# Two-layer tower with two mixtures of experts: the pieces' second products behind the next tile, and four smaller edits

## The edit

Five things change.

1. In the last stage, `quad_down` (the pieces' products down) no longer follows `second_product(i)` of its tile directly: it stands behind `first_product(i + 1)`, where tiles that follow no pass have their second product. The passes are at tiles 2, 5, 8, 12, 15, 18, 22 and 25 in place of 1, 5, 9, 13, 17, 21, 25 and 28. The pieces' rows are turned at tile 1, and the weights of a pass are fetched in two or three portions, the first of them one tile later than before, counted from its predecessor.
2. The experts' numbers of tiles and pieces are counted by VectorE, one number to a partition, and packed by one TensorE product with a constant matrix of powers of 16; the GpSimd function that did it is gone. The first gathers, and the second load of gate-up weights, move from router 1 into the last stage.
3. Both routers choose the two experts from the logits with their maximum subtracted, not from the probabilities. The probabilities go to an own tile and are divided by their sum after the mask.
4. The transposed sums of the Chebyshev attention are stored with the column outside and the order m inside.
5. Two tiles of memory are dropped and one is added.

```diff
-PASS_AT = (1, 5, 9, 13, 17, 21, 25, 28)
+PASS_AT = (2, 5, 8, 12, 15, 18, 22, 25)
...
-            nc.scalar.activation(mem.lg[:, :], mem.lg[:, :], ACT.Exp).then_inc(exped, 1)
+            nc.scalar.activation(mem.probs[:, :], mem.lg[:, :], ACT.Exp).then_inc(exped, 1)
...
-            link(nc.vector.tensor_tensor(lg, lg, mem.s16[:, :, None].broadcast_to([P, NT, NE]), ALU.subtract))
-            nc.vector.memset(mem.r2[:, :], 0.0).then_inc(shifted, 1)
-            dve.wait_ge(exped, layer + 1)
-            link(nc.vector.tensor_reduce(mem.s16[:, :], lg, AX.X, ALU.add))
-            link(nc.vector.reciprocal(mem.s16[:, :], mem.s16[:, :]))
-            link(nc.vector.tensor_tensor(lg, lg, mem.s16[:, :, None].broadcast_to([P, NT, NE]), ALU.mult))
+            nc.vector.tensor_tensor(lg, lg, mem.s16[:, :, None].broadcast_to([P, NT, NE]),
+                                    ALU.subtract).then_inc(shifted, 1)
+            dve.wait_ge(shifted, layer + 1)
...
             for k in range(TOP_K):
-                link(nc.vector.tensor_reduce(mem.s16[:, :], src, AX.X, ALU.max))
-                link(nc.vector.tensor_tensor(best, src, mem.s16[:, :, None].broadcast_to([P, NT, NE]), ALU.is_equal))
-                link(nc.vector.tensor_tensor(best, best, const[:, None, K_DOWN:K_DOWN + NE].broadcast_to([P, NT, NE]),
-                                             ALU.mult))
+                if k == 0:
+                    link(nc.vector.scalar_tensor_tensor(best, lg, 0.0, down, ALU.is_equal, ALU.mult))
+                else:
+                    link(nc.vector.tensor_reduce(mem.s16[:, :], left, AX.X, ALU.max))
+                    link(nc.vector.tensor_tensor(best, left, mem.s16[:, :, None].broadcast_to([P, NT, NE]), ALU.is_equal))
+                    link(nc.vector.tensor_tensor(best, best, down, ALU.mult))
...
+            dve.wait_ge(exped, layer + 1)
+            link(nc.vector.tensor_reduce(mem.s16[:, :], probs, AX.X, ALU.add))
             dve.wait_ge(mask_ready, layer + 1)
-            link(nc.vector.tensor_tensor(cw, lg, mask, ALU.mult))
+            link(nc.vector.tensor_tensor(probs, probs, mask, ALU.mult))
+            link(nc.vector.reciprocal(mem.s16[:, :], mem.s16[:, :]))
+            link(nc.vector.tensor_tensor(cw, probs, mem.s16[:, :, None].broadcast_to([P, NT, NE]), ALU.mult))
...
+                link(nc.vector.tensor_scalar(at_unit[whole, :], mem.bases[whole, 0, :], 4.0, unit[whole, :],
+                                             ALU.mult, ALU.is_le), False)
+                link(nc.vector.tensor_scalar(at_unit[piece, :], mem.bases[piece, 1, :], 4.0 * NFULL, unit[piece, :],
+                                             ALU.add, ALU.is_le))
+                nc.vector.tensor_reduce(of_unit[0:64, :], at_unit[0:64, :], AX.X, ALU.add).then_inc(numbered, 1)
...
+                nc.vector.tensor_tensor(mem.tab1[0:1, :], mem.ps[0:1, 4, 0:N_TAB], const[0:1, K_LESS:K_LESS + N_TAB],
+                                        ALU.subtract).then_inc(tab_ready, 1)
...
+                pe.wait_ge(numbered, 1)
+                nc.tensor.matmul(mem.ps[0:1, 4, 0:N_TAB], of_unit[0:64, :], mem.const[0:64, K_PACK:K_PACK + N_TAB],
+                                 start=True, stop=True).then_inc(packed, 1)
...
-            else:
-                number_units(step_counter(pool, unit_step, [0]))
-                pool.wait_ge(rows_out, 32)
-                pool.wait_ge(ids_ready, 2)
-                for j in range(2):
-                    gather_rows(nc, mem, mem.row_ids[:, j:j + 1], layer, j)
...
-                for i in range(2):
-                    load_gate_up(sp, mem, io, tile_expert(nc, sp, word, i), i)
+                load_gate_up(sp, mem, io, tile_expert(nc, sp, word, 0), 0)
...
+            sp.wait_ge(loaded[3], 16)
+            load_gate_up(sp, mem, io, of(1), 1)
             sp.wait_ge(mem.acc_in, 16 * (T // N + 1))
             load_units(0, range(QUARTERS))
...
                 for c in range(1, FT):
-                    late_by = i - 2 - PASS_AT[c - 1]
-                    if 0 <= late_by < 3:
-                        load_units(c, range(4 * late_by, min(4 * late_by + 4, QUARTERS)))
+                    n, late_by = PASS_AT[c] - PASS_AT[c - 1] - 1, i - 3 - PASS_AT[c - 1]
+                    if 0 <= late_by < n:
+                        each = -(-QUARTERS // n)
+                        load_units(c, range(each * late_by, min(each * late_by + each, QUARTERS)))
...
-            for j in (2, 3):
+            for j in range(4):
                 load(j)
...
                 first_product(i)
-                if i >= 1 and i - 1 not in PASS_AT:
+                if i - 1 in PASS_AT:
+                    quad_down(PASS_AT.index(i - 1))
+                elif i >= 1:
                     second_product(i - 1)
-                if i == 0:
-                    for v in range(2):
+                if i == 1:
+                    for v in range(NQUAD):
                         turn_quad_rows(v)
-                if i == 1:
-                    turn_quad_rows(2)
                 if i in PASS_AT:
                     c = PASS_AT.index(i)
                     quad_up(c)
                     second_product(i, lambda: quad_turn(c))
-                    quad_down(c)
...
-    turned_kv = a.take(4 * M * 32).rearrange("p (n m c) -> p n m c", n=4, m=M)
+    turned_kv = a.take(4 * M * 32).rearrange("p (n c m) -> p n c m", n=4, m=M)
...
-                own = turned_kv[:, 2 * b + o, first:M:2, :].rearrange("p x c -> p c x")
+                own = turned_kv[:, 2 * b + o, :, first:M:2]
```

More of the change, by code:

```diff
@@ L98 @@
 K_UNIT = K_SPARE + 2
-K_ALL = K_UNIT + 4 * N_TAB
+K_PACK = K_UNIT + 1
+K_LESS = K_PACK + N_TAB
+K_ALL = K_LESS + N_TAB
 ARENA = 35840
@@ L834, in stage_router @@
         marks_int = a.take(NR1).bitcast(I32)
-        units_at = a.take(4 * N_TAB * 2 * NE)
         assert a.at <= mem.gu_at
@@ L847, in stage_router @@
     else:
-        tab_ready, bases_ready, unit_step = (sem(t + n) for n in ("tab", "bases", "unit_step"))
+        tab_ready, numbered, packed = (sem(t + n) for n in ("tab", "numbered", "packed"))
+        at_unit = a.take(NE)
+        of_unit = a.take(1)
     tile_known, row_known, marked, found_ready, ids_ready, rows_ready, rows_out = mem.search_sems
@@ L851, in stage_router @@
     FOUND = 2
[L853 to L876, removed]
     with nc.Block() as block:
@@ L996, in _ @@
             first = cmp[:, 1, 0:NT]
+            down = const[:, None, K_DOWN:K_DOWN + NE].broadcast_to([P, NT, NE])
             for k in range(TOP_K):
-                src = lg if k == 0 else left
                 sel = mem.mask[:, k, :].rearrange("p (i e) -> p i e", i=NT)
-                link(nc.vector.tensor_reduce(mem.s16[:, :], src, AX.X, ALU.max))
-                link(nc.vector.tensor_tensor(best, src, mem.s16[:, :, None].broadcast_to([P, NT, NE]), ALU.is_equal))
-                link(nc.vector.tensor_tensor(best, best, const[:, None, K_DOWN:K_DOWN + NE].broadcast_to([P, NT, NE]),
-                                             ALU.mult))
+                if k == 0:
[4 more added lines that the diff above has]
+                    link(nc.vector.tensor_tensor(best, best, down, ALU.mult))
                 link(nc.vector.tensor_reduce(first, best, AX.X, ALU.max))
@@ L1006, in _ @@
                 if k == 0:
-                    link(nc.vector.scalar_tensor_tensor(left, sel, -2.0, lg, ALU.mult, ALU.add))
+                    link(nc.vector.scalar_tensor_tensor(left, sel, -3.0e38, lg, ALU.mult, ALU.add))
             mask = mem.mask_bf[:, :].rearrange("p (i e) -> p i e", i=NT)
@@ L1011, in _ @@
             cw = mem.xw[:, :, C_W:C_W + NE]
+            probs = mem.probs[:, :].rearrange("p (i e) -> p i e", i=NT)
+            dve.wait_ge(exped, layer + 1)
+            link(nc.vector.tensor_reduce(mem.s16[:, :], probs, AX.X, ALU.add))
             dve.wait_ge(mask_ready, layer + 1)
-            link(nc.vector.tensor_tensor(cw, lg, mask, ALU.mult))
+            link(nc.vector.tensor_tensor(probs, probs, mask, ALU.mult))
+            link(nc.vector.reciprocal(mem.s16[:, :], mem.s16[:, :]))
+            link(nc.vector.tensor_tensor(cw, probs, mem.s16[:, :, None].broadcast_to([P, NT, NE]), ALU.mult))
             if layer == 1:
@@ L1050, in full_tiles_and_quarters @@
             def full_tiles_and_quarters():
-                full, quarters, whole, rest, count, key, rank, grown, end, shift, parts = (small[:, n, :] for n in range(11))
-                first_unit = mem.units[:, NE:2 * NE]
+                full, quarters, whole, rest, count, key, rank, grown, end, shift, parts, first_unit = (small[:, n, :] for n in range(12))
                 c32 = cmp[:, 1, 0:NE * 4].rearrange("p (e j) -> p e j", e=NE)
@@ L1077, in full_tiles_and_quarters @@
                 link(nc.vector.tensor_tensor(end, mem.bases[:, 0, :], full, ALU.add), False)
-                link(nc.vector.tensor_scalar(first_unit, mem.bases[:, 1, :], 4.0 * NFULL, None, ALU.add))
```

(37 more changed lines are left out.)

## The computation

```
h = embedding(x)                                       # 2 x 1024 x 256
h = h + softmax_attention(layernorm(h))
h = h + experts_0(layernorm(h))                        # 8 experts, top 2, 256 hidden, and a shared one
# layer 1 attention: features T_0..T_10 of clipped q and k, no softmax
kv  = einsum('bhskm,bhsv->bhkmv', cheb(k), v)
out = einsum('bhsdm,bhdmv->bhsv', cheb(q) * beta, kv)
h = h + out @ w_out.T
# layer 1 experts
t = layernorm(h)
probs = softmax(t @ gate_w.T)
topw, sel = top_k(probs, 2); topw = topw / sum(topw)
gate, up = split(t @ gate_up_w[e].T)
h = h + sum over the two experts e of topw * ((up * gelu(gate)) @ down_w[e].T)
```

## Baseline

| | before |
|---|---|
| median of 3 runs | 1331.66 us |
| profiled execution | 1337.73 us, span 1335.9 us |
| TensorE busy | 1203.4 us (90%) |
| VectorE busy | 703.0 us (53%) |
| ScalarE busy | 517.7 us (39%) |
| GpSimd busy | 237.8 us (18%) |
| DMA | 177.26 MB, mean 133 GB/s |
| Chebyshev attention ends, router 1 begins | 842.3 us |
| first matmul of experts 1 | 909.7 us |
| last matmul of experts 1 | 1315.7 us |

### Its profile

The page is one execution under the profiler, slowest core; times in us unless marked ns, Lnnn a source line. Parts: engine busy times, 40 slices in busy tenths (PEclk is TensorE's granted clock), DMA queues, the critical chain, the costliest instruction groups (busy, mean ns, idle before and its releaser), DMA issues. The chain is left out here.

```text
span 1335.9 us, 21998 instructions
## 1 busy us (share of the span) xinstructions
PE 1203.4 (90%) x7628; PEld 696.0 (52%) x7629; DVE 703.0 (53%) x1341; ACT 517.7 (39%) x1031; POOL 237.8 (18%) x264
## 2 busy tenths in 40 slices
PE   3989999999999998799988998936999999999993
PEld 2612333322333245455544432616889889889883
DVE  6787888877888416666657588571211111111120
ACT  1516777766777754133324735311111111111110
POOL 5020000000000002155640000031212212212222
PEclk9958999999999999899998998957999999999997
DMA  4546303311300032322225000639778769769752
GB/s 126 151 127 184 57 3 49 49 25 28 50 2 2 2 108 82 100 77 79 78 72 172 1 2 1 257 100 334 275 245 315 283 231 329 283 226 336 280 161 24
DMA packets 61223, 177.26 MB, mean 133 GB/s; under 512 B 9153, under 2 KB 31105, under 8 KB 55747
## 3 DMA queue, kind: packets, MB, share of 16 engines
q1 hardware_dynamic: 49462, 154.34, 34.7%
q0 software_dynamic: 11664, 21.61, 7.1%
HBM read 153.29 MB, written 23.54 MB: 132 GB/s over the span
## 5 line engine op out<-in xcount | busy, mean ns | idle before, releaser
L586 DVE TENSOR_REDUCE NM<-banks 128x1 f32<-128x1024 f32 x256 | 300.5, 1218 | 64.1 <-PE banks L632 63.3
L566 ACT ACTIVATE arena<-banks 128x512 f32<-128x512 f32 x512 | 266.6, 602 | 102.7 <-PE banks L663 100.7
L1799 PE MATMUL banks<-arena 128*128 128x128 f32 x2048 | 236.5, 277 | 9.5 <-DVE arena L1752 9.5
L1799 PEld LDWEIGHTS banks<-arena 128*128 128x128 f32 x2048 | 233.4, 193 | 11.3 <-ACT arena L1656 11.2
L632 PE MATMUL banks<-arena 96*128 96x512 bf16 x512 | 172.4, 411 | 4.8 <-DMA arena<-qk_parts 2.9
L1752 DVE TENSOR_TENSOR arena<-arena,banks 128x1024 f32<-128x1024 f32 x32 | 39.1, 1221 | 243.3 <-PE banks L1799 243.3
L663 PE MATMUL banks<-arena 99*128 99x512 bf16 x512 | 154.6, 388 | 4.1 <-issue 2.8
L672 PE MATMUL banks<-arena 128*32 128x512 f32 x1024 | 146.4, 612 | 0.0
L1815 PE MATMUL banks<-arena 128*128 x512 | 118.0, 381 | 0.8 <-DVE arena L1734 0.8
L663 PEld LDWEIGHTS banks<-arena 99*128 99x128 bf16 x512 | 40.4, 98 | 132.7 <-DVE NM L586 75.1
L632 PEld LDWEIGHTS banks<-arena 96*128 96x128 bf16 x512 | 49.0, 100 | 112.0 <-ACT arena L566 45.0
(11 more groups left out here) (261 smaller groups left out, 1357.2 us busy)
## 6 DMA issues: line engine op xcount, KB each, us to landing
arena<-in_gu SPq DMA_DIRECT2D x32, 2048.0 KB, 8.6
h<-in_units SPq DMA_DIRECT2D x40, 384.0 KB, 4.9
xw<-in_units SPq DMA_DIRECT2D x40, 384.0 KB, 9.7
arena<-qk_parts SPq DMA_DIRECT2D x96, 128.0 KB, 5.8
arena<-in_dn SPq DMA_DIRECT2D x8, 1024.0 KB, 8.2
qk_parts<-arena SPq DMA_DIRECT2D x16, 384.0 KB, 3.0
arena<-in_w SPq DMA_DIRECT2D x1, 4608.0 KB, 19.0
rows<-xw SPq DMA_DIRECT2D x2, 2176.0 KB, 8.0
```

The lines of the kernel that those rows point to most:

```text
L566: nc.scalar.activation(mem.e[:, u % 4, j * N:(j + 1) * N], mem.ps[:, pair_of(unit_mod(s, qb, u)).start + j, :], ACT.Exp).then_inc(exp_done, 1)
L586: nc.vector.tensor_reduce(mem.NM[:, qb, mb:mb + 1], mem.ps[:, pair, :], AX.XY, ALU.max, negate=True).then_inc(ms_free, 1)
L1799: ins = nc.tensor.matmul(at, mem.gu[:, i % 2, k, f * P:(f + 1) * P], xgT[:, i % 2, k, :], start=(k == 0), stop=(k == KD - 1))
```

## Expected

TensorE was taken to bound the last stage, VectorE's chain the parts around router 1 and the Chebyshev attention. The terms -4.5 - 1 - 8 - 9.5 + 7 - 9.5 = -25.5 gave 1306 us, range 1297 to 1317.

## Measured

The edit cost 0.75% of the run time.

| | before | after |
|---|---|---|
| median | 1332.4 us (6 runs) | 1342.59 us (6 runs, 1337.59 to 1345.08) |
| ratio to before | | 1.0075, 95% interval 1.0053 to 1.0096 |
| profiled execution, its span | 1337.73, 1335.9 us | 1341.41, 1339.6 us |
| TensorE busy | 1203.4 us | 1203.9 us |
| first product of router 0 | 494.9 us | 487.6 us |

The kernel became slower by 0.75%, where a time 25.5 us shorter was forecast. The two profiled executions differ by 3.7 us of span, the medians by 10.2: the attention ahead of router 0, where the diff has nothing, took 7.3 us less in the profiled execution after. So the stages are compared by their lengths and not by their start times. From the start of router 1 to the first matmul of experts 1 it is 67.3 us before and 56.2 after, a gain of 11.1 us. From that matmul to the end of the span it is 426.2 us before and 451.3 after, a loss of 25.1.

The account below looks back on a forecast made before the run.

Parts of the forecast that it names:

- Chebyshev attention: Four assemblies before router 1: the new layout shortens the strided product and its smaller partner, some 1.3 us each: -4.5 us.
- Routers and start: Shorter choice of experts in router 0, -1 us; router 1 and the start of the experts, with earlier gathers, -8 us.
- Waits for VectorE: Last stage, second first product after each pass: the pieces' products down fill eight waits, 9.5 us in all: -9.5 us.
- Late piece weights: Five gaps of three tiles: 9.4 MB in some 23.6 us at 418 GB/s, 1.4 us late each: +7 us.
- The rival named in the prediction: Pieces' weights at some 290 GB/s: five short gaps stand still nearly 9 us each, about 1345 us; chance of slower 0.03.
- The end: Last adds, 4.6 us apart: with the last pass three tiles earlier, the backlog behind the last tile is gone: -9.5 us.

## Review

### Why the prediction was wrong

The kernel was forecast at 1306 us and took 1342.6, 10.2 us slower than before in place of 25.5 faster. The main cause is that TensorE stood still five times for the weights of the pieces (the quarter tiles of up to 32 rows, which are done in eight passes between the full tiles), and that this cost 26.1 us. It did so once in each gap between two passes that is three tiles long; "short gap" below means such a one, "long gap" one of four tiles. Two moves of the change meet there: the new places of the passes, with five short gaps in place of one, and the new order, with the pieces' products down behind the next tile's first product. With both moves kept, but only half of the piece weights' bytes loaded from the second pass on, the kernel took 1316.9 us, all five waits were gone, and a short gap took 37.3 us in place of 42.5. The waits come from two moves that spoil each other. In the new order the pieces' products down keep the old weights in use 7.4 us longer, and short gaps leave no such time. Four kernels, all with the smaller edits, show it, each with the mean length of its short gaps in the profile:

| | passes at the old places | passes at the new places |
|---|---|---|
| products down directly behind their tile | 1332.0 us; one gap, 44.7 us | 1332.9 us; five gaps, 38.8 us each |
| products down behind the next first product | 1321.3 us; one gap, 43.0 us | 1342.6 us; five gaps, 42.5 us each |

The four times do not differ in the two moves alone. The 1332.0 us keep the changed timing of the fetches and of the weighing of the pieces' rows; the 1332.9 us have the old timing of both, which goes with the old order. With the timing as changed, the new order gave 10.7 us at the old places. But at the old places the late fetches and the late weighing themselves cost some 10 us, by an estimate from the lengths of the last short gap (44.7 us against 39.1 in the kernel before) and of the end (28.6 against 23.9). So the whole new order, with the later timing that goes with it, is worth about nothing there. By the same estimate the new places are not free with the old order either, about 11 us, while the raw difference of 0.9 is within the noise: with them TensorE waits 15.4 us for the last tile's rows. What the runs show without an estimate is the length of a short gap at the new places: 38.8 us with the old order, 42.5 with the new one, where a long gap is 1.4 us shorter with the new order (49.5 and 48.1 us).

Point by point, the terms of the sum:

- **Chebyshev attention, -4.5 forecast, -3.1 measured.** From the first matmul of experts 0 to the start of router 1 it is 282.4 us before and 279.3 after, and between 279.5 and 279.8 in the other kernels with this edit. The mechanism was right: the products fell, 2.19 to 1.36 us and 1.57 to 0.99, in three of the four assemblies (to 1.57 and 1.32 in the last). But the two transposes that now write with a stride went from 0.97 to 1.46 us, which the forecast did not count. Its own figures do not quite fit either, as four times 1.3 us are 5.2.
- **Routers and start, -9 forecast, -8.7 measured.** The forecast took 1 us for a shorter choice of experts in router 0 and 8 for router 1 and the start. Router 0 gained nothing (65.1 and 65.2 us from its first product to the experts' first matmul), so that 1 us was wrong. Router 1 with the entry into the last stage gained 11.1 us; the small product of 1.41 us that ran beside GpSimd fell to 0.29, as forecast. Of this 2.2 were given back: from the first transposes to the third first product it is 35.0 us before, with a pass in it, and 32.1 after, without one; a pass adds 5.1 us (49.54 for four tiles and a pass, less 4 x 10.82 and the wait of 1.2). Waits of 4.5 and 2.2 us stand there, at the second and the third first product; the first is for tile weights, as forecast, and for the second the profile names no releaser.
- **Waits for VectorE, -9.5 forecast, -11.4 measured.** The forecast filled eight waits, 9.5 us in all, with the pieces' products down. Four tiles and a pass took 49.54 us before and 48.12 after, 1.42 less, and there are eight passes. The pair of kernels that differs in the order alone, at the old places, says 10.7. Right.
- **Late piece weights, +7 forecast, +26.1 measured. This is the step that failed.** The forecast divided 9.4 MB, to land in 23.6 us between the first product behind a pass and the next pass, by 418 GB/s, one of the fastest stretches of the kernel before, and took 1.4 us late for each of five gaps. In the first 5 us from there DMA made 226 GB/s and in the next 5 us 364; by the time that TensorE went on, 27.2 us later, 10.0 MB had been moved (5 x 226 + 5 x 364 + 5 x 426 + 5 x 411 + 5 x 380 + 2.2 x 429 kB), on average 367 GB/s. The 10.0 MB hold a part of the next tile's gate-up weights, issued at 965.35 us, ahead of the landing of the last pieces. So each of five passes waited 3.4 to 4.0 us, 18.2 in all, not 7. And a wait costs more than its length, for which the sum had no term: the five gaps took 212.6 us, where five times 37.3 are 186.5. The 7.9 us beyond the waits go with TensorE's clock. Around the first of them TensorE stood still from 968.6 to 972.2 us, and the granted clock was 1.00 (2.4 GHz) until then and half of that (1.2 GHz) from 974 to 976:

```profile
971.00:972.00 1.00, 0.00 (x0) 0.00 (x0) 0.00 (x0) 0.00 (x0) 0.75 (x1) 1.00 1.02 437
...
974.00:975.00 1.00, 1.00 (x16) 0.68 (x12) 0.00 (x0) 0.22 (x1) 0.00 (x0) 0.50 0.91 375
...
977.00:978.00 1.00, 1.00 (x7) 0.87 (x6) 0.09 (x1) 0.00 (x0) 0.00 (x0) 1.00 0.08 12
```

  The Trainium skill, "TensorE: Matmul & The Clock Gate", says in "What's actually happening" that the throttled state is the default and activity releases it; the trace agrees, with 0.50 behind the idle time and 1.00 again from 977 us on. The rival named in the prediction, weights arriving at only 290 GB/s and a kernel of 1345 us, had the right mechanism, weights that come too late in the short gaps, but not its size: 367 GB/s in place of 290, and 5.2 us a gap in place of 9. That its time is near the measured one is chance; the end of the kernel, the next term, made up the rest.
- **The end, -9.5 forecast, +4.8 measured.** The forecast was that the backlog of adds behind the last tile goes, and it did: from the end of the last tile's weighing to the end of the span it is 19.7 us before and 11.0 after. But GpSimd gathers and adds in one order, and the last tile's rows are gathered behind the pieces' six adds. The prediction did not look at that gather. It came 11.4 us late, and the product behind it took 9.4 us at a low clock (0.75 granted from 1299 to 1310 us) where 7.3 are usual, so 13.5 us were lost for 8.7 gained. With the gather put amid the adds the kernel took 1337.0 us, 5.6 less. With the gather ahead of all the adds it took 1342.0, no less, since the adds then started 9.5 us later and became the last chain.

Measured, the terms give -3.1 - 8.7 - 11.4 + 26.1 + 4.8 = +7.7 us, beside 10.2 by the medians; the other 2.5 are not explained. Each of the last two terms alone would have taken the time out of the forecast range of 1297 to 1317: with only the piece weights as measured the sum gives 1325 us, with only the end 1320.

### What to carry to other kernels

When one edit keeps a buffer in use for longer and another shortens the time to its next use, add both to the same gap before adding up gains: here the longer use alone shortened a long gap by 1.4 us, the short gaps alone waited 0.3 us in all, and together each short gap lost 5.2 us. A fetch that must land in a gap is costed from the moment when its place is free, with the average rate of a stretch that begins idle (367 GB/s here), and not by the best rate of another stretch (418). Where one engine issues both gathers and adds in program order, follow both chains to the end before moving either: putting the gather ahead of all adds gave nothing here, putting it amid them 5.6 us. And edits whose stages gain in the trace can give it all back at the end: the smaller edits alone gained over 13 us ahead of the last stage, and the kernel with them took 1332.0 us, no less than before.

### What the runs showed of the hardware

- A DMA stretch of large loads that begins idle is slower at first. The first load of the stretch shown above was issued at 945.62 us, and the rates of the next three whole microseconds were 197, 164 and 344 GB/s, that of the fourth 426. In steps of 5 us it is 226, 364, then 426; the 364 are no longer the start, since the rate had been 426 for two microseconds and fell again, to 305 at the lowest, for a reason that no run shows.
- The highest of the rates read over 5 us were 435 GB/s in the changed kernel (1013 to 1018 us) and 449 in the kernel before (1261 to 1266 us). The Trainium skill, "DMA: Bandwidth & Descriptors", section "Where 436 GB/s comes from", gives 435 GB/s as the fabric's ceiling and about 358 per core as the limit for loads from HBM. The rates are near the first, with one stretch 3% above it, and exceed the second.
- The serial adds into HBM follow each other at 4.6 us near the end of the kernel, when no weights are loaded, and at 5.9 us on average (1265.4 to 1294.9 us, five steps) while gate-up weights come in; single ones took 9.3.
- Five waits of TensorE of 3.6 us on average cost 5.2 us each, with the granted clock at 0.50 for some microseconds behind the wait.
- A transpose of 32x32 blocks that writes with a stride took 0.73 us in place of 0.48, and the product that reads the result with a stride of two words in place of 64 took 1.36 in place of 2.19.
